# First attention stacks filled straight from SBUF, stacks of 75 rows, projection weights reordered by ScalarE

## The edit

- The stacks of the first pass are no longer loaded from HBM: 27 transfers take them from the projection's parts in SBUF to the stack, each of eight rows, as soon as the parts of batch 0 are made. After them both batches are stored, and after both have landed the stack of pass 1 is loaded.
- So that four heads of one dimension lie on neighbouring partitions, the columns of the projection's weights are reordered (dimension first, head inside the group of four second). ScalarE does that together with the scaling of wq and the rotated copies, which VectorE did. The layout of `parts_q` and `parts_k` follows, and a q part is stored in two transfers, one a chunk.
- The row maxima go to rows 72 to 74 (96 to 98 before), the matmuls of L1403 take 75 rows (128 before), those of L1246 72 (96 before). The memset of the q stacks and one of the two memsets of the k stacks are gone.
- The weights are requested by ScalarE's queue (GpSimd's before), the rope tables by SyncE's, in eight transfers. TensorE does the LoRA product after half of the transposes of x.
- On VectorE the rope of item n now takes the rest of item n-1 between the two products and their sum.

```diff
-MROW = 96
+MROW = 72
+SROWS = MROW + 3
...
+def heads_first(w):
+    return w.rearrange("p (g j d) -> p g j d", j=HG, d=DH)
+def dims_first(w):
+    return w.rearrange("p (g d j) -> p g j d", j=HG, d=DH)
...
     @block.gpsimd
-        for n in ("wq", "wv", "wk"):
-            pool.dma_start(raw[n][:], t[f"L0_attn_{n}"]).then_inc(w_loaded, 16)
...
-        nc.gpsimd.memset(k_rows[FIXED:], 0.0).then_inc(cleared, 1)
-
-        pool.wait_ge(cleared, 7)
-        nc.gpsimd.memset(k_rows[MROW:MROW + PARTS], TWO_BF16_ONES).then_inc(m["stacks_filled"], 1)
-        pool.wait_ge(m["stacks_filled"], 2)
+        nc.gpsimd.memset(k_rows[FIXED:SROWS], TWO_BF16_ONES).then_inc(m["stacks_filled"], 1)
+
+        pool.wait_ge(m["stacks_filled"], 1)
...
     @block.sync
+        for table, name in ((cos, "rope_cos"), (sin, "rope_sin")):
+            for g in range(GROUPS):
+                sp.dma_start(table[HG * DH * g:HG * DH * (g + 1)], t[name].unsqueeze(1).to_broadcast([DH, HG, T])
+                             ).then_inc(rope_loaded, 16)
...
     @block.scalar
-        act.dma_start(cos, t["rope_cos"].unsqueeze(0).to_broadcast([H, DH, T])).then_inc(rope_loaded, 16)
-        act.dma_start(sin, t["rope_sin"].unsqueeze(0).to_broadcast([H, DH, T])).then_inc(rope_loaded, 16)
-        for g in range(4):
+        for n in ("wq", "wk", "wv"):
+            act.dma_start(raw[n][:], t[f"L0_attn_{n}"]).then_inc(w_loaded, 16)
...
+        def order(n, w, w_rot, source, scale):
+            nc.scalar.activation(dims_first(w[:]), heads_first(source[:]), ACT.Copy, scale=scale).then_inc(w_ordered, 1)
+
+            act.wait_ge(w_ordered, n + 1)
+            r = w_rot[:].rearrange("p (n two j) -> p n two j", two=2, j=HG)
+            v = w[:].rearrange("p (n two j) -> p n two j", two=2, j=HG)
+            nc.scalar.activation(r[:, :, 0, :], v[:, :, 1, :], ACT.Copy, scale=-1.0).then_inc(w_ready, 1)
+            nc.scalar.activation(r[:, :, 1, :], v[:, :, 0, :], ACT.Copy).then_inc(w_ready, 1)
+
+        copy_x(0)
+        copy_x(1)
+
+        act.wait_ge(w_loaded, 3 * 16)
+        order(0, wk, wk_rot, raw["wk"], 1.0)
+
+        act.wait_ge(w_folded, 2)
+        order(1, wq, wq_rot, folded["wq"], QK_SCALE)
+        copy_x(2)
+        copy_x(3)
+
     @block.tensor
+        pe.wait_ge(squares_set, 4)
+        turn_x(0)
+        turn_x(1)
+
         pe.wait_ge(lora_loaded, 4 * 16)
...
         mm.then_inc(ab_done, 1)
+        turn_x(2)
+        turn_x(3)
 
     @block.vector
-        q_rows = m["qs"][:].rearrange("p s n j c -> p (s n j c)").bitcast(F32)
-        nc.vector.memset(q_rows[FIXED:], 0.0).then_inc(m["stacks_filled"], 1)
...
-        nc.vector.tensor_scalar(wq[:], folded["wq"][:], QK_SCALE, None, ALU.mult).then_inc(w_chain, 1)
-
-        dve.wait_ge(w_chain, 3)
-
-        for rot, w in ((wq_rot, wq), (wk_rot, raw["wk"])):
-            r = rot[:].rearrange("p (n two) -> p n two", two=2)
-            v = w[:].rearrange("p (n two) -> p n two", two=2)
-            nc.vector.tensor_scalar(r[:, :, 0:1], v[:, :, 1:2], -1.0, None, ALU.mult).then_inc(w_ready, 1)
-            nc.vector.tensor_copy(r[:, :, 1:2], v[:, :, 0:1]).then_inc(w_ready, 1)
...
     # the rope in project()
-            dve.wait_ge(w["rope_loaded"], 32)
-            for what, n in plan:
-                if what == "rest":
-                    take_rest(n)
-                    continue
+            dve.wait_ge(w["rope_loaded"], 2 * GROUPS * 16)
+            for n in ns:
...
                 nc.vector.tensor_tensor(crossed, rot_bank[n % 2], w["sin"][:, tc], ALU.mult).then_inc(turned, 1)
+                if n > 0:
+                    take_rest(n - 1)
 
                 dve.wait_ge(turned, 2 * n + 2)
...
                 nc.vector.tensor_tensor(source[n % 2], straight, crossed, ALU.add).then_inc(whole, 1)
+            take_rest(ns[-1])
...
     def store(sp, b):        # of both projections
-            to = (m["parts_k"][p, :, heads, :].rearrange("d h t -> h d t") if which else
-                  m["parts_q"][p, :, :, heads, :].rearrange("d c h t -> h d c t"))
-            sp.dma_start(to, parts[:, which, p, b * T:b * T + T]).then_inc(stored, 16)
+            if which:
+                sp.dma_start(m["parts_k"][p, b], parts[:, which, p, b * T:b * T + T]).then_inc(stored, 16)
+            else:
+                for c in range(NCH):
+                    sp.dma_start(m["parts_q"][p, b, :, c, :, :],
+                                 parts[:, 0, p, b * T + CH * c:b * T + CH * c + CH]).then_inc(stored, 16)
...
     # the opening in attention()
         @block.sync
         def _(sp):
+
+            sp.wait_ge(m["stacks_filled"], 1)
+            for p in range(PARTS):
+                for which in range(2):
+
+                    sp.wait_ge(projected["part_made"][p], 2 * NCH - 1 + which)
+                    part = projected["parts"][0:HG * DH, which, p, :]
+                    for k in range(PARTS):
+                        row = DH * (PARTS * k + p) if which else DH * (PARTS * p + k)
+                        if which:
+                            sp.dma_start(ks[row:row + DH, 0, :, :], part[:, 0:T]).then_inc(stacks_in[0], 16)
+                        else:
+                            for c in range(NCH):
+                                sp.dma_start(qs[row:row + DH, 0, c, :, :], part[:, CH * c:CH * c + CH]
+                                             ).then_inc(stacks_in[0], 16)
             projected["store"](sp, 0)
-
-            sp.wait_ge(m["stacks_filled"], 2)
-            sp.wait_ge(projected["stored"], BATCH_STORED)
-            load(sp, 0)
+            projected["store"](sp, 1)
+
+            sp.wait_ge(projected["stored"], B * BATCH_STORED)
             load(sp, 1)
-            projected["store"](sp, 1)
...
-                    mm = nc.tensor.matmul(st[pair][c:c + VW, jj, 0:w], ks[:, slot, j, kb * P + c:kb * P + c + VW],
-                                          qs[:, slot, qc, j, q0:CH], start=True, stop=not diagonal)
+                    mm = nc.tensor.matmul(st[pair][c:c + VW, jj, 0:w], ks[0:SROWS, slot, j, kb * P + c:kb * P + c + VW],
+                                          qs[0:SROWS, slot, qc, j, q0:CH], start=True, stop=not diagonal)
```

More of the change, by code:

```diff
@@ L120, in build @@
         m["vst"] = sb("vst", [P, SLOTS, KB, HG, VW])
-        m["parts_q"] = nc.dram_tensor("parts_q", (PARTS, DH, NCH, B * H, CH), BF16, kind="Internal").ap()
-        m["parts_k"] = nc.dram_tensor("parts_k", (PARTS, DH, B * H, T), BF16, kind="Internal").ap()
+        m["parts_q"] = nc.dram_tensor("parts_q", (PARTS, B, P // HG, NCH, HG, CH), BF16, kind="Internal").ap()
+        m["parts_k"] = nc.dram_tensor("parts_k", (PARTS, B, P, T), BF16, kind="Internal").ap()
         m["slots"] = nc.dram_tensor("slots", (SLOT_ROWS, ROW), F32, kind="Internal").ap()
@@ L193, in load_attention_1 @@
     folded = {n: sb(f"folded_{n}", [P, P]) for n in ("wq", "wv")}
+    wk = sb("wk_ordered", [P, P])
     wq, wq_rot, wk_rot = sb("wq_scaled", [P, P]), sb("wq_rot", [P, P]), sb("wk_rot", [P, P])
@@ L197, in load_attention_1 @@
     w_loaded, x_loaded = sem("a1_w_loaded"), [sem(f"a1_x_loaded{g}") for g in range(4)]
-    a_turned, a_copied, ab_done, w_chain = (sem(f"a1_{n}") for n in ("a_turned", "a_copied", "ab_done", "w_chain"))
+    a_turned, a_copied, ab_done, w_folded, w_ordered = (
+        sem(f"a1_{n}") for n in ("a_turned", "a_copied", "ab_done", "w_folded", "w_ordered"))
     x_turned, x_copied = sem("x_turned"), sem("x_copied")
@@ L249, in _, with copy_x @@
             act.dma_start(lora_b[n][:], t[f"L0_attn_B{n}"]).then_inc(lora_loaded, 16)
-        act.dma_start(cos, t["rope_cos"].unsqueeze(0).to_broadcast([H, DH, T])).then_inc(rope_loaded, 16)
-        act.dma_start(sin, t["rope_sin"].unsqueeze(0).to_broadcast([H, DH, T])).then_inc(rope_loaded, 16)
-        for g in range(4):
+        for n in ("wq", "wk", "wv"):
+            act.dma_start(raw[n][:], t[f"L0_attn_{n}"]).then_inc(w_loaded, 16)
+        def copy_x(g):
             act.wait_ge(x_turned, g + 1)
@@ L256, in _, with turn_x @@
                                  ACT.Copy).then_inc(x_copied, 1)
+        def order(n, w, w_rot, source, scale):
[13 more added lines that the diff above has]
+        copy_x(3)
     @block.tensor
     def _(pe):
-        pe.wait_ge(squares_set, 4)
-        for g in range(4):
+        def turn_x(g):
             pe.wait_ge(x_loaded[g], 16)
@@ L293, in _ @@
                                            scalar=LORA_SCALE, in1=raw["w" + n][:], op0=ALU.mult,
-                                           op1=ALU.add).then_inc(w_chain, 1)
-        dve.wait_ge(w_chain, 2)
-        nc.vector.tensor_scalar(wq[:], folded["wq"][:], QK_SCALE, None, ALU.mult).then_inc(w_chain, 1)
-        dve.wait_ge(w_chain, 3)
-        for rot, w in ((wq_rot, wq), (wk_rot, raw["wk"])):
-            r = rot[:].rearrange("p (n two) -> p n two", two=2)
-            v = w[:].rearrange("p (n two) -> p n two", two=2)
```

(49 more changed lines are left out.)

## What the kernel has to compute

```python
q = query @ wq + query @ Aq @ Bq * LORA_SCALE        # first attention
k = query @ wk
v = query @ wv + query @ Av @ Bv * LORA_SCALE
q, k = apply_rope(q, sin, cos), apply_rope(k, sin, cos)
scores = where(causal, -1e9, q k^T / sqrt(8)); attn = softmax(scores); out = (attn v) @ wo
x = layernorm(x + out)
# then: x = layernorm(x + ffn(x)), where ffn(x) is
x = x + msa(layernorm(x))       # 16 heads, softmax(q k^T / sqrt(8)) v, not causal
x = x + moe(layernorm(x))       # argmax gate over 8 experts, gelu, HID = 512
```

## Baseline

| what | value |
|---|---|
| time, median of 3 | 818.46 us (816.68 to 818.6) |
| profiled execution: its time / its span | 816.94 us / 815.2 us |
| PE busy | 725.9 us (89%) |
| DVE busy | 651.6 us (80%) |
| ACT busy | 471.0 us (58%) |
| POOL busy | 192.1 us (24%) |
| PE busy from 0 to 19, 19 to 41 and 41 to 60 us | 6.10, 18.78 and 1.86 us |
| PE busy from 110 to 200 us / from 500 to 680 us | 89.21 / 177.73 us |

### Profiler output for the unedited kernel

How to read it: one execution, slowest core, us unless ns; L and a number is a source line. 1 busy time by engine, 2 the same in 40 slices (tenths; PEclk the granted TensorE clock), 3 DMA queues, 4 the chain that set the end, 5 groups by cost and what they waited for, 6 DMA issues and landing times. The chain is left out here.

```text
span 815.2 us, 27372 instructions
## 1 busy us (share of the span) xinstructions
PE 725.9 (89%) x11871; PEld 366.2 (45%) x11871; DVE 651.6 (80%) x1382; ACT 471.0 (58%) x588; POOL 192.1 (24%) x341
## 2 busy tenths in 40 slices
PE   3819999999899999988999999999999999960995
PEld 2413455555445555434344444444444444330984
DVE  5839988888887889998899999989999998033564
ACT  1320466566465665656777777766677777940542
POOL 8222211211232121103211100121212111123587
PEclk9965999999999999999999999999999999995998
DMA  5252203324231541431133322102021000044230
GB/s 130 66 121 89 59 5 94 78 86 126 49 113 36 170 120 48 120 78 49 35 88 117 113 79 76 53 7 55 7 68 35 9 3 2 2 135 136 79 88 26
DMA packets 44247, 58.11 MB, mean 71 GB/s; under 512 B 7191, under 2 KB 37032, under 8 KB 42976
## 3 DMA queue, kind: packets, MB, share of 16 engines
q1 hardware_dynamic: 41920, 51.95, 22.6%
q0 software_dynamic: 1600, 3.36, 1.3%
q10 hardware_dynamic: 608, 1.07, 0.6%
HBM read 28.74 MB, written 27.67 MB: 69 GB/s over the span
## 5 line engine op out<-in xcount | busy, mean ns | idle before, releaser
L1259 DVE TENSOR_REDUCE a_maxima<-mx 128x1 f32<-128x512 f32 (+3 forms) x896 | 513.1, 626 | 61.1 <-PE mx L1249 34.4
L1416 ACT ACTIVATE a_probs<-st 128x1024 f32<-128x1024 f32 x448 | 395.7, 932 | 217.7 <-PE st L1403 118.0
L1246 PE MATMUL mx<-ks,qs 96*32 96x512 bf16 (+3 forms) x3584 | 319.3, 368 | 32.4 <-DMA ks<-parts_k 17.2
L1403 PE MATMUL st<-qs,ks 128*32 128x512 bf16 (+3 forms) x3584 | 259.0, 358 | 1.0 <-ACT a_probs L1416 0.6
L1436 PE MATMUL po<-a_probs,vst 128*32 128x512 f32 (+3 forms) x1792 | 211.5, 546 | 0.1
L1246 PEld LDWEIGHTS mx<-ks,qs 96*32 96x32 bf16 x3584 | 97.5, 96 | 211.9 <-DVE a_maxima L1259 103.4
L1403 PEld LDWEIGHTS st<-qs,ks 128*32 128x32 bf16 x3584 | 95.5, 97 | 67.2 <-ACT a_probs L1416 11.4
L1219 POOL TENSOR_TENSOR a_mparts<-a_mrows,a_zeros 16x128 bf16<-16x128 f32 x32 | 14.3, 447 | 404.4 <-DVEq L1299 404.4
L1436 PEld LDWEIGHTS po<-a_probs,vst 128*32 128x32 f32 x1792 | 53.9, 111 | 35.6 <-ACT a_osb L1446 1.3
L1249 PE MATMUL mx<-mask_qk,identb 128*32 128x128 bf16 x1024 | 59.7, 231 | 0.0
L1406 PE MATMUL st<-mask_kq,identb 128*32 128x128 bf16 x1024 | 52.6, 219 | 0.0
(11 more groups left out here) (178 smaller groups left out, 525.5 us busy)
## 6 DMA issues: line engine op xcount, KB each, us to landing
slots<-no_token SPq DMA_DIRECT2D x27, 642.5 KB, 6.3
qs<-parts_q SPq DMA_DIRECT2D x48, 192.0 KB
ks<-parts_k SPq DMA_DIRECT2D x48, 192.0 KB
w<-in_L_ffn_w SPq DMA_DIRECT2D x8, 512.0 KB, 7.5
moe_taken<-slots SPq DMA_DIRECT2D x23, 128.5 KB, 2.1
parts_q<-a_probs SPq DMA_DIRECT2D x6, 256.0 KB, 4.6
parts_k<-a_probs SPq DMA_DIRECT2D x6, 256.0 KB, 4.7
qs<-a_mparts SPq DMA_DIRECT2D x96, 4.0 KB, 2.3
```

The costliest lines, as they stand in the source:

```text
L1246: mm = nc.tensor.matmul(bank(e)[c:c + VW, 0:w], qs[0:MROW, slot, qb // QPC, j, q:q + VW], ks[0:MROW, slot, j, ck * CH:ck * CH + w], start= ...
L1259: nc.vector.tensor_reduce(maxima[:, slot, qb // QPC, QPC * j + qb % QPC, ck:ck + 1], bank(e)[:, 0:w], X, ALU.max).then_inc(*release(e))
L1403: mm = nc.tensor.matmul(st[pair][c:c + VW, jj, 0:w], ks[:, slot, j, kb * P + c:kb * P + c + VW], qs[:, slot, qc, j, q0:CH], start=True, st ...
L1416: nc.scalar.activation(probs[:, (2 * s + pair) % PROBS, :, 0:w], st[pair][:, :, 0:w], ACT.Exp).then_inc(exp_done, 1)
```

## Forecast, written ahead of the run

TensorE was taken as nearly full from 110 us on, so the gain was how much earlier the exp steps begin: 818.5 - 9 = 809.5 us. It predicted 809.0 us, range 803 to 815 us.

## Measured

The edit cost 0.86% of the run time.

The changed kernel takes 825.25 us (median of 5 runs, 824.08 to 828.67) where the kernel before took 818.6 us (median of 5, 816.68 to 819.82). The ratio is 1.0086, with a 95% interval from 1.0070 to 1.0102: it is slower, by 6.7 us. The span of the profiled execution is 826.1 us.

The account below looks back on a forecast made before the run.

Parts of the forecast that it names:

- The shorter contraction (75 rows for 128) streams the same columns and I give it nothing: In TensorE's matmuls over the stacks: 75 rows instead of 128 stream the same columns, so no gain was counted.
- Start of the projection near 15 us, 4 us earlier: In the opening: without the wq scaling's 4.06 us beside GpSimd's memset, the first projection comes near 15 us, not 18.71.
- 0.35 us saved for each rope item by taking the rest of the item before it ahead of its sum: VectorE's rope: GpSimd's subtraction falls on the products instead of the sum, saving 0.35 us an item, 2.5 us over eight.
- Direct transfers, stack there near 46 us, scores for the maxima 14 us earlier: Opening: 27 issues of about 0.6 us end near 44 us, stack near 46; units start 14 us earlier than 60.08.
- Loads at 140 GB/s, maxima in near 71.5 us: SyncE's queue: stores at 220 GB/s to 60 us, stack 1's load at 140 to 70, then maxima near 71.5 us.
- So the steps start near 71.5 instead of 80.70 us: 9 us saved: Start of the exp steps: near 71.5 us instead of 80.70, with the 9 us taken off the whole time.
- The other side, 822 us if the direct transfers and the stores run at half rate: Opening's transfers: at half rate, stack 1 and maxima land only near 84 us, time about 822 us; slower given 0.03.

## Looking back

### Why the prediction was wrong

Words used below: a stack is the tile with all products of parts of a query or key group; TensorE makes each pass's scores once for their row maxima (96 rows before, 72 after) and, when the maxima are in the stack, again for the exp (128 rows before, 75 after), which are the exp steps. The rows left out hold zeros.

The forecast was 809 us, 9 us faster, and the kernel is 6.7 us slower. The measured cause is two side effects, neither of which was in the sum: matmuls over fewer rows, which leave TensorE at half clock for longer, and loads of k that run on three DMA engines. Starting from the changed kernel at 825.25 us, putting the zero rows back gives 818.59 us (6.7 us), and then loading k in transfers of eight rows gives 812.84 us (5.8 us more). Without both, the change is 5.5 us faster than the kernel before, still 3.5 us short of the 9 that were forecast. Done alone in the kernel before, the fewer rows cost 10.6 us (829.08 against 818.44 us) and k loads from three parts cost 7.2 us (825.61 us). The rows are the larger of the two in every pair.

Point by point:

- **"The shorter contraction (75 rows for 128) streams the same columns and I give it nothing."** This step failed, and it is the larger of the two that did: undone alone it takes the whole loss away (818.59 us), where the other undone alone leaves 820.68 us. The half of it about the duration was right: at a granted clock of 1.00, from 500 to 680 us, TensorE did 2580 matmuls in 177.73 us with 75 and 72 rows and 2573 in 177.73 us with 128 and 96. But the clock is not always 1.00. With the fewer rows alone in the kernel before, the granted clock from 81 to 94 us was 0.54 (1.2 GHz for nearly all of it) where it had been 0.98, and TensorE did 213 matmuls instead of 309 while busy for 12.89 of 13 us; from 214 to 226 us it was 0.58 instead of 1.00. Which of the two shortened matmuls does how much stays open: with only the one for the maxima at 72 rows, the median was 819.02 us, within the noise, but four of ten executions took 821.3 to 822.0 us, and the profiled one of these had 0.56 from 81 to 94 us. The Trainium skill says in "TensorE: Matmul & The Clock Gate" (What's actually happening) that a monitor sets the clock by how busy the array has been. The trace agrees on the two levels, 0.50 and 1.00; the busy time that the profile prints does not foretell them here, as it was higher in the slow stretch (12.89 us of 13) than in the fast one (11.86 us).
- **Start of the projection near 15 us, 4 us earlier.** Right in direction, too small: it began at 10.20 us, 8.5 us earlier. The scaling of wq took 4.06 us on VectorE and takes 0.44 us on ScalarE, and the LoRA product now comes before half of the transposes, which the forecast had not counted. That the memsets are gone matters little: with them put back the projection began at 10.80 us.
- **0.35 us saved for each rope item by taking the rest of the item before it ahead of its sum.** Wrong (and eight times 0.35 are 2.8 us, not the 2.5 of the sum). The items take longer: from the first product of the first item to the end of the last sum 26.0 us (13.02 to 38.98) against 23.8 us before (22.60 to 46.36). The sum fell from 1222 to 1043 ns in the mean, but the rest rose from 681 to 1045 ns: GpSimd's subtraction did not move to where only the products were (they stayed at 692 and 680 ns), it now stretched the sum of one item (19.53 us, 1.64 us long) and the rest of the next (22.49 us, 1.65 us long) in turn.
- **Direct transfers, stack there near 46 us, scores for the maxima 14 us earlier.** It held, partly by luck: 27 transfers were issued one behind the other from 21.93 to 41.1 us, 0.7 us each and not 0.6, and the scores for the maxima began at 43.72 us, 16.4 us earlier than before. The earlier start (8.5 us, not 4) made up for the dearer issues and the longer items. Batch 0's parts were whole at 30.7 us, as forecast (31), but the 36 us set against it for the kernel before was a misreading: there the last part was made at 39.3 us.
- **Loads at 140 GB/s, maxima in near 71.5 us.** The mechanism was named rightly (maxima queued behind stores and the load of stack 1), and the stores had landed by 55.8 us, 4 us ahead of the forecast, but the rate was taken from the kernel before, whose layout the change gave up (and the sum gave 10 us to 1.15 MB, which at 140 GB/s take 8.2 us). The load ran at 77 GB/s on 0.21 of the engines instead of 136 GB/s on 0.69, which for the load of one stack is an estimated 15 us, and the first exp step came at 74.91 us instead of 71.5, 14.6 us after the first maxima were issued. The reason is the shape of the source: before, the three parts of eight dimensions lay evenly, one axis of 24 rows; in the new layout the parts are an outermost axis of three. Breaking the evenness alone, in the kernel before, gave 77 GB/s on 0.20. The Trainium skill, "DMA: Bandwidth & Descriptors" (Why a DMA increments its semaphore by 16 and not by 1), says that a transfer uses as many engines as the largest number up to 16 that divides the outermost sizes on both sides. An estimate by that rule is 12 engines for sizes of 24 and 24, and 3 for 3 and 24. The trace agrees with the 3: 0.20 and 0.21 of 16 are 3.2 and 3.4 engines. The 12 is not seen alone, as 0.69 of 16 (11) is for loads of q and k together.
- **"So the steps start near 71.5 instead of 80.70 us: 9 us saved."** The carrying over failed too. They started 5.8 us earlier, but behind a wait of 10.4 us and at a granted clock of 0.50 from 75 to 87 us, in the changed kernel; by the sums of the first pass (102.97 against 105.06 us) only 2.1 us were left. From there to the end the changed kernel lost 13.0 us more in the profiled executions: 3.4 us up to the pass behind the pause near 210 us and 2.9 us up to the one behind the pause near 353 us, where the clock fell or stayed low for longer, 3.2 us up to 492 us, most of it in two later waits for maxima (1.5 and 1.4 us), 0.6 us in the passes behind, and 2.9 us after them, where the granted clock from 720 to 780 us was 0.69 instead of 0.77. Even with the zero rows and the loads of eight rows the exp steps began at 73.50 us, behind a wait of 8.2 us for the first maxima, so 7.2 us and not 9 were won there.
- **The other side, 822 us if the direct transfers and the stores run at half rate.** These were not slow: the stores of both batches took 14.6 us from first issue to landing, where the forecast had 14 to 15. It was the loads of stacks whose rate nearly halved (136 to 77 GB/s), and undone alone they give back 4.6 us. A slower kernel had been given a chance of 0.03.

### What to carry to other kernels

Leaving zero rows out of a matmul saves no time where the clock is full, and it can cost time through the clock: compare the granted clock of the stretches behind each pause before counting such a change as free. When a tensor in HBM gets a new layout, work out for each transfer that reads it which axis is outermost and whether it still merges with the next, and read the DMA share in a stretch that holds only that load; a rate from the old layout doesn't carry over. Small transfers on a critical path are better not issued behind big ones on few engines: the first maxima took 14.6 us from issue to use behind such a load, and their transfers landed in 1.8 us in the kernel before. No run here issued them ahead of it.

### What the runs showed of the hardware that was not expected

- The number of rows of a matmul changed the granted clock, even where the rows left out are zeros. With 128 and 96 rows 72 us of the 815.2 us were at half clock, with 75 and 72 rows in the same kernel 104 us of 828.5 us (0.937 in the mean), at the same durations of a matmul at full clock. With the zero rows put back into the changed kernel it was 78 us of 816.8 us (0.952). Why stays open, as does the part of each of the two matmuls: with 72 instead of 96 rows for the maxima alone the median was 819.02 us, within the noise. The opening shows it best. In one profiled execution of each kernel, from the first exp step to the rise of the clock (from the clock in windows of 3 us):

| kernel (rows for the maxima, for the exp) | first exp step | clock rises | later by |
|---|---|---|---|
| before (96, 128) | 80.70 | 81.6 | 0.9 us |
| before, k loads from three parts (96, 128) | 81.97 | 83.0 | 1.0 us |
| changed, zero rows back (96, 128) | 76.28 | 79.5 | 3.2 us |
| changed, zero rows back and k by eight rows (96, 128) | 73.50 | 77.0 | 3.5 us |
| before, fewer rows for the maxima alone (72, 128) | 80.66 | 92.4 | 11.7 us |
| before, fewer rows (72, 75) | 80.84 | 92.9 | 12.1 us |
| changed (72, 75) | 74.91 | 86.9 | 12.0 us |
| changed, k by eight rows (72, 75) | 75.52 | 87.1 | 11.6 us |

- A busy TensorE alone did not raise the clock: in the kernel before it made the scores for the maxima from 62 to 74 us, busy for 10.99 of 12 us, at 0.50 throughout.
- One unused row in a tensor in HBM, which is never moved, cost 7.2 us: with it the parts and the dimensions of the load no longer make one even axis, and the load ran on 0.20 of the DMA engines instead of 0.69.
- The order of instructions that was meant to take VectorE's sum out of the way of GpSimd's subtraction made a longer period (3.25 us an item where it was 3.0). In turn, the sum of one item and the rest of the next now ran beside it (1.64 and 1.65 us, where alone they take 0.68), so such an order has to be worked out over two items.
